# Another order of the work of the first two tiles in a fused two-layer FFN kernel

### Which function is being tuned?

```python
# layer 0, b = 128 rows of conditions, x is (128, 32, 512)
h = gelu(gelu(cond @ W0 + b0) @ W1 + b1)
att = softmax(h @ W2 + b2)                            # 128 x 8
agg_w = einsum('bk,koi->boi', att, weight)            # a 32 x 32 matrix for each b
y = einsum('boi,bih->boh', agg_w, x) + (att @ bias_k)[:, :, None]
top1 = argmax(y @ gate_w.T + expert_bias)             # of 4 experts, rank 8
x = x + y @ W_up.T + lora_delta(y, top1)
# layer 1
c = grouped_conv1d(x, taps 9, groups 4) + (cond @ c_weight.T)[:, :, None] + bias
route = top2 of softmax(c @ W_gate.T), normalized     # of 8 experts, rank 16
x = x + c @ W_base.T + b_base + ((c @ A) * route) @ B
```

### What does the change do?

In the head, W2 and b2 are loaded earlier, the second half of wup_raw is issued later, and the context weights' matmuls move into tile 0. On VectorE, the mixing weights of tile 1, the low parts of fill 5 and others are placed elsewhere. Fills 9 to 12 move from body 0, ahead of up(1), to body 1 behind up(1); the fill of g1 comes ahead of that of b1 and uses ps_turn. GpSimd makes y_lo of tile 1 before it reorders g1 and b1. The weights of tiles 5 on are computed at the end of body 1, copied and stored in body 2, and all four loads of `mix_all` are issued in body 2 (before: two in body 2, two in body 3).

```diff
                       base_hi[:, :, 0, HALF:HALF + P], base_lo[:, :, 0, HALF:HALF + P]))
+        fills.append(((g1p_ready, 1), [g1_p[:, k * P:(k + 1) * P] for k in range(KC)], KC, E1,
+                      base_hi[:, :, 0, HALF + P:L1W], base_lo[:, :, 0, HALF + P:L1W]))
                       b1_hi[:].rearrange("p (m q) -> p q m", q=NQ), b1_lo[:].rearrange("p (m q) -> p q m", q=NQ)))
-        fills.append(((g1p_ready, 1), [g1_p[:, k * P:(k + 1) * P] for k in range(KC)], KC, E1,
-                      base_hi[:, :, 0, HALF + P:L1W], base_lo[:, :, 0, HALF + P:L1W]))
                    ps_base[:, 0], ps_base[:, 1], ps_ct[:, 0], ps_conv[:, 0],
-                   ps_base[:, 0], ps_base[:, 1], ps_ct[:, 0]]
+                   ps_base[:, 0], ps_turn[:, 0], ps_base[:, 1]]
                      (fill_lo, 3), (fill_lo, 4), (fill_lo, 5), (ctx_ready, 1),
-                     (fill_lo, 7), (fill_lo, 8), (fill_lo, 9)]
+                     (fill_lo, 7), (zT_ready, 1), (fill_lo, 8)]
...
             sp.dma_start(W1_s[:], W1).then_inc(in_mlp[1], 16)
+            sp.dma_start(W2_s[:], W2).then_inc(in_mlp[2], 16)
             sp.dma_start(wmix_s[:], wmix.rearrange("k o i a -> o k (i a)")).then_inc(in_mix, 16)
-            sp.dma_start(W2_s[:], W2).then_inc(in_mlp[2], 16)
-            sp.dma_start(b2_s[:], b2.partition_broadcast(P)).then_inc(in_mlp[2], 16)
...
             def body(i, par):
+                if isinstance(i, int) and i == 2:
+                    sp.wait_ge(mixb_ready, 2)
+                    sp.dma_start(mix_dram, mix_b[:].rearrange("b i o -> b (i o)")).then_inc(mixb_out, 16)
                     if not isinstance(i, int) or i + 2 < NT:
-                        if isinstance(i, int) and i == 0:
-                            sp.wait_ge(xtp_done, 1)
+                        if isinstance(i, int) and i < 2:
+                            sp.wait_ge(xtp_done, i + 1)
...
                     sp.dma_start(rows[:, cols], rows_dram[cols].partition_broadcast(P)).then_inc(rows_in[1], 16)
-                if isinstance(i, int) and i == 1:
-                    sp.wait_ge(mixb_ready, 2)
-                    sp.dma_start(mix_dram, mix_b[:].rearrange("b i o -> b (i o)")).then_inc(mixb_out, 16)
-                if isinstance(i, int) and i in (2, 3):
-                    if i == 2:
-                        sp.wait_ge(mixb_out, 16)
-                        sp.wait_ge(mix_zero, 1)
-                    for s in range((i - 2) * SPT // 2, (i - 1) * SPT // 2):
+                if isinstance(i, int) and i == 2:
+                    sp.wait_ge(mixb_out, 16)
+                    sp.wait_ge(mix_zero, 1)
+                    for s in range(SPT):
...
             cp.then_inc(lb_copied, 1)
-            pool.wait_ge(x_in[0], 16)
-            order_x(0, 0)
...
                 order_rows(base_p[:, dc], wbase_raw[:, dc], basep_ready)
+            pool.wait_ge(x_in[0], 16)
+            order_x(0, 0)
             order_rows(a1_p, a1_raw, a1p_ready)
+            pool.wait_ge(y32_done, 2)
+            pool.wait_ge(yhi_done, 2)
+            pool.tensor_tensor(y_lo[:], y32[:], y_hi[:], ALU.subtract).then_inc(ylo_done, 1)
...
                     order_x(i + 1, 1 - par)
-                if once(i + 1):
+                if once(i + 1) and once(i - 1):
...
             act.dma_start(b1_s[:], b1.rearrange("(p a) -> p a", a=1)).then_inc(in_mlp[1], 16)
+            act.dma_start(b2_s[:], b2.partition_broadcast(P)).then_inc(in_mlp[2], 16)
             act.activation(h1T[:, 0:1], ident[:, 0:1], ACT.Gelu).then_inc(table_loaded, 1)
-            for half in range(2):
+            def load_up(half):
                     .then_inc(in_up[half], 16)
+            load_up(0)
             act.activation(h1T[:], ps_mix[:, 0, 0:P], ACT.Gelu, bias=b0_s[:, 0:1]).then_inc(gelu_done, 1)
+            load_up(1)
...
             def body(i, par):
+                if isinstance(i, int) and i == 1:
+                    high_part(NF2 - 1)
                     x_high(i, 0)
+                if isinstance(i, int) and i == 1:
+                    high_part(NF2)
                     x_high(i, 1)
+                if isinstance(i, int) and i == 1:
+                    high_part(NF2 + 1)
+                if isinstance(i, int) and i == 2:
+                    act.wait_ge(mixb_done, 1)
+                    act.activation(mix_columns(0), ps_conv[:, 0].rearrange("b (o i) -> b o i", i=C), ACT.Copy)\
+                        .then_inc(mixb_ready, 1)
...
                     y_high(1)
+                if isinstance(i, int) and i == 1:
+                    high_part(NF2 + 2)
...
                 if isinstance(i, int) and i == 0:
-                    for n in range(NF1 + 2, NF):
-                        high_part(n)
+                    high_part(NF1 + 2)
                     act.activation(conv_columns(conv_hi), conv_turns(), ACT.Copy).then_inc(convhi_ready, 1)
-                    act.wait_ge(mixb_done, 1)
-                    act.activation(mix_columns(0), ps_conv[:, 0].rearrange("b (o i) -> b o i", i=C), ACT.Copy)\
-                        .then_inc(mixb_ready, 1)
...
-            dve.wait_ge(in_conv, 16)
-            dve.wait_ge(taps_zero, 1)
-            dve.tensor_copy(taps[:, :, NP - 1:NP - 1 + TAPS], wconv_s[:].rearrange("o (i k) -> o i k", k=TAPS))\
-                .then_inc(taps_ready, 1)
...
                 .then_inc(attb_ready, 1)
+            dve.wait_ge(in_conv, 16)
+            dve.wait_ge(taps_zero, 1)
+            dve.tensor_copy(taps[:, :, NP - 1:NP - 1 + TAPS], wconv_s[:].rearrange("o (i k) -> o i k", k=TAPS))\
+                .then_inc(taps_ready, 1)
...
             low_part(NQ - 1)
+            low_part(NQ)
                             .to_broadcast([P, GP, NP, CG])).then_inc(wctx_copied, 1)
-            low_part(NQ)
-            low_part(LB_FILL)
-            dve.wait_ge(ctx_done, 1)
-            dve.wait_ge(in_fside, 32)
-            dve.tensor_tensor(biasT[:], ps_conv[:, 0, 0:GP * B].rearrange("p (g b) -> p g b", g=GP),
-                              fside_s[:].unsqueeze(2).to_broadcast([P, GP, B]), ALU.add).then_inc(ctx_ready, 1)
             mix_sums(1, 1)
+            mix_blocks(1, 0)
+            mix_blocks(1, 1)
...
                         ALU.mult, ALU.mult).then_inc(hw_done, 1)
+                if isinstance(i, int) and i == 2:
+                    dve.wait_ge(mixb_done, 2)
+                    dve.tensor_copy(mix_columns(1), ps_mix[:, 0].rearrange("b (o i) -> b o i", i=C))\
+                        .then_inc(mixb_ready, 1)
...
                     turned_low(i - 2)
-                if isinstance(i, int) and i < 2:
-                    mix_blocks(i + 1, 0)
-                    mix_blocks(i + 1, 1)
+                if isinstance(i, int) and i == 0:
+                    low_part(LB_FILL)
+                if isinstance(i, int) and i == 1:
+                    mix_blocks(2, 0)
+                    mix_blocks(2, 1)
+                    low_part(NF2 - 1)
+                    low_part(NF2)
+                    low_part(NF2 + 1)
+                    dve.wait_ge(consts_ready, 1)
+                    dve.wait_ge(fill_lo, NF2 + 1)
+                    dve.tensor_copy(slots, iota8[:]).then_inc(slots_ready, 1)
...
                     turn_c(i - 1, 1)
+                if once(i):
+                    x1_sum(i, par)
                     low_part(NF1)
-                if once(i):
-                    x1_sum(i, par)
+                if isinstance(i, int) and i == 1:
+                    low_part(NF2 + 2)
...
                     y_sum(i + 1)
+                if isinstance(i, int) and i == 0:
+                    low_part(NF1 + 1)
                 if isinstance(i, int) and i == 0:
-                    for n in range(NF1 + 1, NF):
-                        low_part(n)
+                    dve.wait_ge(ctx_done, 1)
+                    dve.wait_ge(in_fside, 32)
+                    dve.tensor_tensor(biasT[:], ps_conv[:, 0, 0:GP * B].rearrange("p (g b) -> p g b", g=GP),
+                                      fside_s[:].unsqueeze(2).to_broadcast([P, GP, B]), ALU.add).then_inc(ctx_ready, 1)
+                    low_part(NF1 + 2)
                         .then_inc(conv_ready, 1)
-                    dve.wait_ge(mixb_done, 2)
-                    dve.tensor_copy(mix_columns(1), ps_turn[:, 0].rearrange("b (o i) -> b o i", i=C))\
-                        .then_inc(mixb_ready, 1)
-                    dve.wait_ge(consts_ready, 1)
-                    dve.wait_ge(fill_lo, NF)
-                    dve.tensor_copy(slots, iota8[:]).then_inc(slots_ready, 1)
...
             fill(NQ)
-            pe.wait_ge(wctx_copied, 1)
-            for gp in range(GP):
-                mm = pe.matmul(ps_conv[:, 0, gp * B:(gp + 1) * B], wctxT[:, gp].rearrange("c p o -> c (p o)"), condT[:],
-                               start=True, stop=True)
-            mm.then_inc(ctx_done, 1)
             fill(LB_FILL)
+            def make_ctx():
+                pe.wait_ge(wctx_copied, 1)
+                for gp in range(GP):
```

(30 more changed lines are left out.)

### Where does the old version spend its time?

One profiled execution on the slowest core, in us unless ns is written; L12 is line 12 of the kernel. 1 busy time (PEld: TensorE's weight loads), 2 busy tenths in 40 slices (PEclk: granted clock), 3 DMA queues, 4 the chain that ended last, 5 costly groups with the idle time before them and its releaser, 6 DMA issues.

```text
span 376.2 us, 9139 instructions
## 1 busy us (share of the span) xinstructions
PE 351.5 (93%) x2593; PEld 344.5 (92%) x2593; DVE 240.2 (64%) x981; ACT 135.9 (36%) x410; POOL 200.2 (53%) x229
## 2 busy tenths in 40 slices
PE   2877899699999999999999999999999999999985
PEld 1764889599999999999999999999999999999974
DVE  4776468456666666676676666666676667666653
ACT  3265133224433333434333433433333333443330
POOL 8594275405555555554555555555555555555430
PEclk9998799989999999999999999999999999999999
DMA  8734078603333333223333343333333332332221
GB/s 159 199 112 122 0 161 162 146 10 79 84 84 84 84 84 80 60 58 79 79 75 76 82 84 84 84 84 83 68 68 60 79 79 75 77 84 56 59 57 57
DMA packets 54301, 31.98 MB, mean 85 GB/s; under 512 B 43868, under 2 KB 44300, under 8 KB 54288
## 3 DMA queue, kind: packets, MB, share of 16 engines
q1 hardware_dynamic: 39776, 27.68, 30.2%
q10 hardware_dynamic: 14272, 3.73, 7.0%
q0 software_dynamic: 240, 0.41, 0.4%
HBM read 14.35 MB, written 8.93 MB: 62 GB/s over the span
## 4 chain that ended last, share of the span: by engine, by line
PE 86%; DMA 4%; DVE 4%; issue 2%; SPq 2%; ACT 1%; ACTq 1%; DVEq 0%
PE ps_base L1081 18%; PE ps_up L918 17%; PE ps_base L1086 9%; PE ps_up L923 9%; PE ps_mix L980 7%; PE ps_mix L940 6%; PE ps_conv L940 6%; PE ps_base L1057 6%; PE ps_up L965 3%; DMA xq<-x1s 2%; DMA b_s<-in_L_cond_b 2%; PE ps_turn L949 1%; DMA mix_all<-agg_mix 1%; PE ps_turn L957 1%; SPq L294 1%
## 5 line engine op out<-in xcount | busy, mean ns | idle before, releaser
L473 POOL TENSOR_TENSOR y_lo<-y,y_hi 128x512 fp32r<-128x512 f32 x31 | 40.0, 1291 | 120.6 <-ACT y_hi L529 120.6
L1081 PE MATMUL ps_base<-base_hi,c_hi 128*128 128x392 f32 (+1 forms) x256 | 78.2, 322 | 1.8 <-ACT c_hi L571 1.3
L918 PE MATMUL ps_up<-up_hi,y_hi 128*128 128x292 f32 (+1 forms) x256 | 72.5, 306 | 3.7 <-DMA mix_all<-agg_mix 3.7
L1081 PE MATMUL ps_base<-base_lo,c_hi 128*128 128x392 f32 (+1 forms) x256 | 75.3, 311 | 0.0
L918 PE MATMUL ps_up<-up_lo,y_hi 128*128 128x292 f32 (+1 forms) x256 | 70.3, 295 | 0.0
L452 POOL TENSOR_TENSOR xq_lo<-xq,xq_hi 128x260 fp32r<-128x260 f32 x64 | 47.5, 744 | 29.7 <-ACT xq_hi L511 29.7
L461 POOL TENSOR_TENSOR x1b<-x1s,bbase_s 128x256 f32<-128x256 f32 x64 | 56.5, 909 | 0.0
L918 PEld LDWEIGHTS ps_up<-up_hi,y_hi 128*128 128x128 f32 x256 | 49.6, 194 | 5.3 <-issue 5.3
L1081 PEld LDWEIGHTS ps_base<-base_hi,c_hi 128*128 128x128 f32 x256 | 48.2, 188 | 2.3 <-DVE ot L756 2.2
L918 PEld LDWEIGHTS ps_up<-up_lo,y_hi 128*128 128x128 f32 x256 | 49.7, 194 | 0.0
L1086 PE MATMUL ps_base<-base_hi,c_lo 128*128 128x392 f32 (+1 forms) x256 | 48.5, 311 | 0.0
(11 more groups left out here) (178 smaller groups left out, 659.8 us busy)
## 6 DMA issues: line engine op xcount, KB each, us to landing
xt<-in_x SPq DMA_DIRECT2D x32, 256.0 KB, 2.7
out_x<-ot SPq DMA_DIRECT2D x32, 256.0 KB, 2.0
xq<-x1s SPq DMA_DIRECT2D x160, 32.5 KB, 2.1
xq<-x1s ACTq DMA_DIRECT2D x96, 32.5 KB, 2.2
rows<-agg_rows SPq DMA_DIRECT2D x2, 597.0 KB, 4.7
wbase_raw<-in_L_ffn_W_base SPq DMA_DIRECT2D x2, 512.0 KB, 5.5
rows<-agg_rows SPq DMA_DIRECT2D x1, 598.0 KB, 4.6
wup_raw<-in_L_ffn_W_up ACTq DMA_DIRECT2D x2, 256.0 KB, 5.4
```

Source lines behind the costliest of these rows:

```text
L473: pool.tensor_tensor(y_lo[:], y32[:], y_hi[:], ALU.subtract).then_inc(ylo_done, 1)
L918: pe.matmul(into, y_hi[:, k], w[:, k, cols], start=(k == 0 and w is up_hi), stop=False, skip_group_check=True)
L1081: pe.matmul(ps_base[:, j, 0:width], c_hi[:, q], w[:, q, j, 0:width], start=(q == 0 and w is base_hi), stop=False, skip_group_check=True)
```

### What were the times without the change?

| what | before |
|---|---|
| profiled execution | 378.09 us, span 376.2 us |
| TensorE busy | 351.5 us, 93% |
| VectorE, ScalarE, GpSimd busy | 64%, 36%, 53% |
| TensorE busy from 30 to 33 us | 0.73 of 3.00 us |
| end of base(0) (L1081, L1086) | about 49.9 us |
| wait of TensorE for the copy of the context weights, at 20.71 us | 1.24 us |
| VectorE copy of half of mix_b (L857) | 1.09 us |
| VectorE copy to wmix_rep (L649), from 6.78 us | 2.69 us |
| landing of the store of mix_b, after issue at 51.10 us | 6.0 us |
| landing of a load of mix_all (median of 4) | 4.3 us |

### What did the forecast say?

TensorE, busy 93% of the span, was taken to set the end. Terms -4.0 + 0.7 - 5.4 + 0.5 - 0.4 gave -8.6 us; with 0.6 us kept back, 370.1 us was predicted, between 367.3 and 374.0 us.

### What happened to the run time?

Change in run time: -2.6%.

The kernel after takes 368.73 us (median of 4 runs, 368.37 to 368.96), beside 378.43 us for the kernel before (377.68 to 380.1): a ratio of 0.9737, with a 95% interval of 0.9702 to 0.9771, so 9.7 us or 2.6% faster. The profiled spans are 376.2 us before and 367.2 us after, 9.0 us apart.

The account below looks back on a forecast made before the run.

Parts of the forecast that it names:

- one large term: Ahead of tile 4: issuing all four mix_all loads in tile 2 gains 5.4 us.
- two smaller ones: Tiles 0 and 1: 4.0 us gained less 0.7 us, head 0.4 us more; tile 2: a cost of 0.5 us.
- the 0.6 us kept back for waits not seen: Whole kernel: a reserve of 0.6 us held against the summed gain of 8.6 us.
- the place of the mix_all loads: Ahead of tile 4: loads issued some 8 us earlier end a 3.73 us wait and 1.7 us of low clock.
- Tiles 0 and 1: Up(1) ahead of fills 9 to 12: base(0) ends near 46 us, not 49.9; 4.0 us gained.
- returning low clock: Tiles 0 and 1: 0.7 us taken off the 4.0 us gain for low clock that returns.
- The waits behind up(1): Tile 1: a small stall for y_lo, then fills, evictions and conv(0), with about 3 us of waits in all.
- wait of 1.24 us for the context weights: Tile 0: this TensorE wait goes, and half of it comes back inside tile 0.
- Tile 2: VectorE's 1.09 us copy of mix_b stands ahead of the gate chain: a cost of 0.5 us.
- The head: Before tile 0: earlier W2 and b2 are hidden behind the 2.69 us copy to wmix_rep, gaining 0.4 us.

### Why the prediction came out right, and which of its steps did not

The total was right: 370.1 us were forecast and 368.73 us measured, in place of 378.43 us. It is so because one large term was right and two smaller ones erred in opposite directions by about 1.4 and 1.5 us, which was luck; the 0.6 us kept back for waits not seen were not needed.

**The main cause was the place of the mix_all loads.** The forecast gave 5.4 us to it: 3.73 us of waiting ahead of tile 4, and 1.7 us of low clock behind that wait. With all four loads issued in tile 2 and nothing else changed, the kernel before went from 379.45 to 374.16 us, 5.3 us; with half of them put back into tile 3, the kernel after went up to 374.86 us, with a wait of 3.89 us and a granted clock of 0.50 over 71 to 77 us. In the kernel after, the steps from up(3) to up(5) are 3.89 + 1.58 = 5.5 us shorter. The queue of SyncE shows why, before and then after: the last two loads were issued from 70.51 us, behind five loads of xq, and up(4) could begin at 75.23 us; now all four are issued from 57.53 us, and up(4) begins at 67.98 us without a wait.

```profile
70.51 1.24 SPq L366 DMA_DIRECT2D mix_all<-agg_mix  x2
```

```profile
57.53 4.17 SPq L364 DMA_DIRECT2D mix_all<-agg_mix  x4
```

In both kernels the code puts TensorE's wait for these loads at the end of body 3, ahead of all of tile 4, though the first matmul that reads mix_all (L980) starts at 82.53 us in the kernel before, 7.3 us behind the start of up(4). A later place for the wait might have won as much; no run tried it. A load of mix_all moves 128 KB in pieces of 32 floats, 128 bytes, and lands 4.3 us after its issue, where a load of x with 256 KB in whole rows lands in 2.7 us. The Trainium skill, "DMA: Bandwidth & Descriptors", section "Why small descriptors are slow (HBM only)", says that every packet has a fixed overhead inside the DMA engine; the trace agrees in direction, though the two loads also differ in what else was moving.

**The low clock followed the idle gap.** With TensorE kept busy by 32 spare transposes in the gap, the granted clock stayed at 1.00 (2.4 GHz) and tile 4 took 10.35 us, against 11.85 us in the kernel before, where the clock was 0.58 and 0.56 over 76 to 80 us. The Trainium skill, "TensorE: Matmul & The Clock Gate", section "What's actually happening", puts it as "the default state is throttled, and activity releases the throttle"; these windows agree. The total with the transposes, 378.78 against 379.45 us, is too close to show the 1.5 us.

**Tiles 0 and 1 gave less than forecast, through a term left out.** The forecast measured them at the end of base(0), the base product of tile 0 in body 1, which was to move from 49.9 to 46 us: 4.0 us, less 0.7 us for returning low clock, 3.3 us. Base(0) did end at 45.6 us, and that already holds what the head gave, which the sum then took once more as 0.4 us. But the matmuls of wk, which before came ahead of up(1), now run behind base(0), from 45.65 to 47.56 us, and this 1.9 us was not put into the sum. At the next point where both kernels have done the same work, the start of up(2), the lead is 2.34 us. With the fills put back ahead of up(1) this lead was gone (up(2) at 50.32 us, total 372.2 us), so what is left of it does come from up(1) ahead of the fills. Most of it is clock: from up(0) to up(2) TensorE was idle 5.39 us with the fills in front and 4.77 us in a run with the new order whose clock stayed at 1.00, but busy 24.52 and 21.75 us for the same work; in the kernel before it was idle 4.59 and busy 23.70 us. The waits behind up(1) were put at about 3 us in all; from up(1) to up(2) TensorE was idle 16.22 - 14.00 = 2.22 us in the kernel after.

**Tile 0 kept nothing of its earlier start.** The step said that TensorE's wait of 1.24 us for the context weights would go and come back by half, and up(1) would begin near 29.6 us. The wait went, but another took its place: TensorE stood 1.94 us ahead of up(0) for the low part of the last up weights, which VectorE made late, as it had itself waited 0.98 us for the load of rows. Up(0) began 0.86 us earlier, but the z transpose came at 26.27 us and not at 25.71, and up(1) at 31.34 us. VectorE's first gate stood until 24.50 us for a wait on two DMAs with one semaphore: the gate needs the expert bias, but it also waited for b_base, which lands last. With the bias on its own semaphore the gate began at 22.41 us and up(1) at 29.25 us, both 1.05 us earlier than in a run whose code differs up to there by this semaphore alone and whose clock was full as well. That kernel took 367.31 us, a ratio of 0.9667 in place of 0.9737. The rest of the later z transpose is the low part of the LoRA weights, 0.69 us on VectorE, which now stands ahead of it.

**Tile 2 became shorter, not longer.** The forecast charged 0.5 us, because VectorE now copies half of mix_b (1.11 us) ahead of its gate. Tile 2 took 57.85 - 47.56 = 10.29 us, and 61.21 - 49.90 = 11.31 us before. The two rows of the timeline, TensorE before and then after, show one of the reasons:

```profile
51.23 0.81 PE L923 MATMUL ps_up<-up_hi,y_lo 128*128 128x292 f32 x4
...
52.98 0.33 PE L949 MATMUL ps_turn<-ident,hw 128*128 128x128 f32 x1 [0.40 <-DVE hw L792]
```

```profile
48.74 0.70 PE L948 MATMUL ps_up<-up_hi,y_lo 128*128 128x292 f32 x4
...
49.76 0.27 PE L974 MATMUL ps_turn<-ident,hw 128*128 128x128 f32 x1
```

Before, up(2) followed base(0) at once, and its y_lo and then the expert weights hw were late. After, the wk matmuls run in between, and both are there when TensorE comes to them. The copy is hidden too: it ran from 47.70 to 48.81 us, and VectorE then waited 0.66 us for TensorE before the gate at 49.48 us. Since tile 2 is also short with the fills put back (10.53 us), the fills are not its cause; that it is the wk matmuls was read from the traces and not run alone.

**The head** was forecast at 0.4 us and gave 0.55 us on the softmax input (VectorE begins it at 9.63 us, before at 10.18 us): W2 and b2 are in time, and the 2.81 us copy to wmix_rep sets it, as said.

The terms then read: head, tiles 0 and 1 together 3.7 us forecast and 2.34 us measured, tile 2 minus 0.5 and plus 1.02, the loads 5.4 and 5.5; together 8.6 and 8.8 us, the latter in one trace of each kernel.

### What carries over to other kernels?

When work is moved past a checkpoint, compare the two kernels only at a point where both have done the same work; a lead read where one has work still to do is too large by exactly that work. Look for a single long wait on a DMA in an otherwise gapless TensorE timeline, and count it with the clock behind it: here moving the issue of two loads by one tile was worth 5.3 us, over half of a change that touched every engine. A semaphore shared by two loads makes the first user wait for the later of them.

### What did the runs show of the hardware that was not expected?

The granted clock fell behind stretches without a gap as long as the 3.73 us ahead of tile 4 too: in the kernel before, the longest idle time of TensorE between 30 and 33 us was 1.91 us, but it was busy 0.73 of 3.00 us, and the clock was 0.50 over 37 to 42 us. In the first tiles the low stretch moves between kernels whose code there is the same: the kernel after had 0.72 over 20 to 25 us, and the kernel with its loads split had 1.00 there. It cost the former little, since from up(0) to up(1) were 10.59 us and 10.28 us: VectorE's gate waited for its DMA at that time anyway. The kernel with the bias on its own semaphore had 0.83 over 30 to 50 us in its profiled run, and its span, 368.3 us, was longer than that of the kernel after, while its median time was shorter. So one profile alone can rank such kernels wrongly by a microsecond or two.
